# A transformer stack with ten weight slots for twelve, longer rings, recut loads and gates, and new orders on every engine

### What is the reference?

```python
for i in range(4):                                  # DIM 256, 16 heads of 64, MLP 1024
    h = _ln(x, ln1_g[i], ln1_b[i]); q, k, v = jnp.split(h @ w_qkv[i], 3, axis=-1)
    x = _mha(_heads(q), _heads(k), _heads(v)) @ w_sa_o[i] + b_sa_o[i] + x
    h = _ln(x, ln2_g[i], ln2_b[i]); q = h @ w_q[i]
    k, v = jnp.split(context @ w_kv[i], 2, axis=-1)  # context 375 x 192 per row
    x = _mha(_heads(q), _heads(k), _heads(v)) @ w_ca_o[i] + b_ca_o[i] + x
    h = _ln(x, ln3_g[i], ln3_b[i])
    x = jax.nn.gelu(h @ w_ff1[i] + b_ff1[i], approximate=False) @ w_ff2[i] + b_ff2[i] + x
tok = input_tokens @ W_proj + b_proj                 # the context again
attn = softmax(x @ tok.T / sqrt(256)); routed = attn @ tok
ps_n, in_n = _ln(x, g_state, beta_state), _ln(routed, g_input, beta_input)
u = sigmoid([ps_n, in_n] @ W_u + b_u); r = sigmoid([ps_n, in_n] @ W_r + b_r)
cand = tanh([r * ps_n, in_n] @ W_n + b_n)
out = _ln((1 - u) * x + u * cand, g_out, beta_out)
```

### What was edited?

The slot table goes from twelve to ten: ff_1 takes the slots of sa_q and ca_q, sa_o and ff_2 those of sa_v. The probability ring becomes eight long, the key ring seven. The first loads start with a context half and a value block in place of x, and ca_k.0 is the fifth weight block, where it was the seventh. In the routing layer, gain and offset of the input norm are applied by rows before the transpose (rc, rn) with rows loaded by an own DMA; after it ScalarE copies the high part and VectorE subtracts, in place of three VectorE steps. Each gate is cut into single-bank jobs by output half (m), and the third gate's last products are jobs of their own (gp). The new jobs ta hold the tanh, rp, um and ns the gate arithmetic by halves. The order lists of all five engines are new; only their ends and beginnings are given here.

```diff
--- before.py
+++ after.py
 FF_V = 0
 L1_V = FF_V + 8 * L
-NCOLS = L1_V + 12
+NCOLS = L1_V + 8
 
 ROW_G, ROW_B, ROW_OUT = range(3)
 
-SLOT = {"sa_q": 0, "ca_q": 0, "sa_k": 2, "ca_o": 2, "sa_v": 4, "ff_1": 4, "sa_o": 6, "ff_2": 6, "ca_k": 8, "ca_v": 10,
-        "l1_r": 0, "l1_n": 1, "l1_p": 10, "l1_u": 11}
-SLOTS = 12
+SLOT = {"sa_q": 0, "ca_q": 0, "ff_1": 0, "sa_k": 2, "ca_o": 2, "sa_v": 4, "sa_o": 4, "ff_2": 4, "ca_k": 6, "ca_v": 8,
+        "l1_p": 8, "l1_u": 9, "l1_r": 0, "l1_n": 1}
+SLOTS = 10
 STAGES = 2
 OWN_STAGE = 6
 
-K_RING, P_RING = 5, 5
+K_RING, P_RING = 7, 8
...
 PE_WORDS = (
-    "turn.0.1:0 turn.0.0:1 v.0.1.4:0 v.0.1.5:2 v.0.0.5:3 v.0.0.1:1 v.0.0.2:4 qk.0.0:5 qk.0.1:1 qk.0.2:3 qk.0.4:2 "
-    "qk.0.6:3 qk.0.3:4 qk.0.5:5 qk.0.7:4 ss.0.0:0 ss.0.1:4 sv.0.0.1:2 sv.0.1.0:3 ss.0.2:6 ss.0.3:0 k.0.0:2 k.0.1:3 "
-    "k.0.2:4 sv.0.0.0:5 st.0.0:6 st.0.1:2 sv.0.1.1:5 st.0.2:0 v.0.0.0:6 st.0.3:2 sp.0.0:7 sp.0.1:5 sp.0.2:0 sp.0.3:1 "
...
-    "tT.1.1:2 f.3.0:3 f.3.1:6 f.3.2:3 f.3.3:0 tk.0.0:3 y.3.2.0.0.4:6 y.3.2.0.4.8 y.3.2.1.0.4:3 xt.0:6 y.3.2.1.4.8 "
-    "s1.0:4 xt.1:2 tk.1.1:3 s1.1:2 t1.0:5 p1.0:3 t1.1:2 turn.12.1:4 turn.12.0:5 p1.1:2 it.0:3 gs.r.0:4 it.1:2 "
+    "v.0.0.2:0 v.0.0.0:1 v.0.1.4:2 v.0.0.4:3 v.0.1.5:4 v.0.0.3:5 turn.0.1:1 v.0.0.5:6 turn.0.0:3 v.0.0.1:7 k.0.0:6 "
+    "qk.0.3:3 qk.0.0:0 qk.0.2:1 qk.0.6:6 qk.0.4:3 qk.0.7:2 qk.0.1:3 qk.0.5:2 ss.0.0:0 ss.0.1:2 ss.0.2:4 sv.0.1.1:6 "
+    "sv.0.0.0:7 sv.0.1.0:6 ss.0.3:0 st.0.0:2 k.0.1:7 sv.0.0.1:6 k.0.2:2 st.0.1:4 k.0.3:3 sp.0.0:6 sp.0.1:4 v.0.1.0:5 "
...
+    "f.3.1:0 f.3.2:7 f.3.3:0 tk.1.0:4 y.3.2.0.0.4:7 y.3.2.0.4.8 y.3.2.1.0.4:0 xt.0:1 y.3.2.1.4.8 s1.0:1 xt.1:0 "
+    "tk.1.1:4 s1.1:0 t1.0:1 turn.12.0:5 p1.0:1 t1.1:0 turn.12.1:4 p1.1:5 gs.r.0.0:4 gs.u.1.0:0 gs.r.1.0:1 it.0:5 "
+    "gs.u.0.0:6 it.1:7 gs.r.1.2 gs.r.0.2 gs.u.0.2 gs.n.0.2:1 gs.n.1.2:7 gs.u.1.2 gp.0.0 gp.1.0 gp.0.1 gp.1.1 yt.0:6 "
+    "yt.1:7")
...
 ACT_WORDS = (
-    "wh.0.ca_v.0 warm.Exp.s ctx.1 turn.0.1 wh.0.ca_v.1 ctx.0 wh.0.sa_q.0 turn.0.0 wh.0.sa_k.0 wh.0.sa_k.1 "
...
-    "warm.Gelu.3 ot.3.1.3 wh.3.ff_2.0 turn.11.0 wh.3.ff_2.1 turn.11.1 f.3.0 tT.0.0 f.3.1 f.3.2 f.3.3 warm.Exp.3 "
-    "wh.4.l1_u.0 xt.0 tT.1.1 xt.1 s1.0 t1.0 s1.1 t1.1 turn.12.0 turn.12.1 gr gu gn")
+    "warm.Exp.s ctx.0 wh.0.ca_v.0 ctx.1 wh.0.ca_v.1 wh.0.sa_q.0 v.0.0.0 wh.0.sa_k.0 v.0.0.4 wh.0.ca_k.0 v.0.0.2 "
...
+    "wh.4.l1_u.0 turn.11.0 warm.Gelu.3 tT.1.0 turn.11.1 f.3.0 f.3.1 wh.4.l1_r.0 f.3.2 f.3.3 warm.Exp.3 tT.1.1 "
+    "wh.4.l1_n.0 xt.1 s1.0 t1.0 turn.12.0 s1.1 t1.1 turn.12.1 it.0 it.1 ta.r.1 ta.r.0 ta.u.0 ta.u.1 ta.n.0 ta.n.1")
...
 DVE_WORDS = (
-    "stat.0.0 stat.0.1 cen.0.1 norm.0.1 ctx.1 turn.0.1 cen.0.0 norm.0.0 wl.0.ca_v.1 ctx.0 turn.0.0 wl.0.sa_q.0 "
...
-    "tk.1.0 s1.0 stat.12.1 tk.1.1 cen.12.1 norm.12.0 s1.1 norm.12.1 rt.0 turn.12.0 turn.12.1 rt.1 rn.0 rn.1 it.0 "
-    "it.1 gr gu gn yt.1 yt.0 out.1 out.0")
+    "ctx.0 wl.0.ca_v.0 ctx.1 stat.0.1 wl.0.ca_v.1 stat.0.0 cen.0.1 cen.0.0 norm.0.1 norm.0.0 wl.0.sa_q.0 wl.0.sa_k.0 "
...
+    "g.3.0 tT.0.1 g.3.1 g.3.2 g.3.3 wl.4.l1_r.0 tk.0.0 res.12.0 tk.1.0 stat.12.0 xt.0 tk.0.1 res.12.1 s1.0 cen.12.0 "
+    "stat.12.1 ri.0 norm.12.0 s1.1 cen.12.1 tk.1.1 turn.12.0 ri.1 norm.12.1 rt.0 turn.12.1 rc.0 rt.1 rn.0 rc.1 rn.1 "
+    "it.0 it.1 rp.1 rp.0 um.0 um.1 ns.0 ns.1 yt.0 yt.1 out.0 out.1")
...
 POOL_WORDS = (
-    "bias.10.0 wl.3.ff_1.1 pow.11.0 pow.11.1 bias.11.0 wl.3.ff_2.0 wl.3.ff_2.1 bias.11.1 pow.12.0 wl.4.l1_u.0 "
-    "pow.12.1 rt.0 rt.1 out.1 out.0")
+    "bias.10.0 wl.3.ff_1.0 wl.3.ff_1.1 wl.3.ff_2.1 pow.11.0 wl.4.l1_p.0 pow.11.1 bias.11.0 wl.4.l1_u.0 bias.11.1 "
+    "pow.12.0 pow.12.1 rt.0 rt.1 wl.4.l1_n.0 out.0 out.1")
...
 SP_WORDS = (
-    "x w.0.ca_v.0 rows.0 ctx.1 w.0.ca_v.1 ctx.0 w.0.sa_q.0 w.0.sa_k.0 w.0.sa_k.1 w.0.sa_q.1 w.0.sa_v.0 w.0.sa_v.1 "
...
+    "ctx.0 w.0.ca_v.0 ctx.1 w.0.ca_v.1 x rows.0 w.0.sa_q.0 w.0.sa_k.0 w.0.ca_k.0 w.0.sa_k.1 w.0.sa_q.1 rows.1 cols "
...
+    "w.3.ff_1.1 w.3.ff_2.0 w.3.ff_2.1 w.4.l1_p.0 w.4.l1_u.0 w.4.l1_r.0 rows.12 w.4.l1_n.0 rin rows.13 store.0 "
...
-WIDE = ("ss", "st", "s", "t", "gs", "gn")
+WIDE = ("ss", "st", "s", "t")
...
+    RI = free[0:T, 6 * D:8 * D].rearrange("p (k d) -> p k d", k=2)
...
-    inT, nsT, rp, hh = kT[:, 0:2, :], kT[:, 2:4, :], kT[:, 4:6, :], kT[:, 6:8, :]
-    xkept = rT
+    xkept, nsT, rp, hh = kT[:, 0:2, :], kT[:, 2:4, :], kT[:, 4:6, :], kT[:, 6:8, :]
...
                 if kind == "x":
                     sp.dma_start(X[:, :, :].rearrange("p b d -> p (b d)"), x).then_inc(x_in, 16)
+                elif kind == "cols":
                     sp.dma_start(cols[:, :], cols_in).then_inc(cols_loaded, 16)
...
+                elif kind == "rin":
+                    sp.wait_ge(ready["p"], PE_NTH["p", L - 1, 2 * HP - 1])
+                    sp.dma_start(RI.rearrange("p k d -> p (k d)"),
+                                 rows_in[EVENTS + 1:EVENTS + 2, 0:2 * D].broadcast_to([T, 2 * D])).then_inc(in_rows, 16)
...
                 elif kind == "gs":
 
-                    _, which, rows = job
+                    _, which, m, rows = job
                     await_block(pe, L, "l1_" + which)
                     for b in range(B):
                         if rows == 0:
                             low_ready(L * PHASES, b)
                         else:
                             await_freed(pe, ("it", b))
+                    hs, ls = (hTh, hTl) if rows == 0 else (inTh, inTl)
+                    gate(o[:, 0:T2], "l1_" + which, m, hs, ls, rows, job in BANK, rows == 2 and which != "n") \
+                        .then_inc(ready[kind], 1)
+                elif kind == "gp":
+
+                    _, m, k = job
+                    pe.wait_ge(rp_split, DVE_NTH["rp", k])
+                    wh, wl = wblock("l1_n")
+                    cc = slice(k * D + m * 128, k * D + m * 128 + 128)
+                    three(o[:, 0:T2], wh[:, cc], wl[:, cc], rph[:, k, :], rpl[:, k, :], False, k == 1) \
+                        .then_inc(ready[kind], 1)
...
+                elif kind == "it":
+                    b = job[1]
+                    act.wait_ge(ready[kind], PE_NTH[job])
+                    copy(inTh[:, :, b * T:(b + 1) * T], o[:, 0:T2].rearrange("p (k t) -> p k t", k=2)).then_inc(in_high, 1)
+                elif kind == "ta":
+
+                    _, which, m = job
+                    if which == "n":
+                        act.wait_ge(ready["gp"], PE_NTH["gp", m, 1])
+                        nc.scalar.activation(cT[:, m, :], o[:, 0:T2], ACT.Tanh,
+                                             bias=cols[:, L1_V + 6 + m:L1_V + 7 + m]).then_inc(freeing(job), 1)
+                    else:
+                        dst, c0 = (rT, 2) if which == "r" else (uT, 0)
+                        act.wait_ge(ready["gs"], PE_NTH["gs", which, m, 2])
+                        nc.scalar.activation(dst[:, m, :], o[:, 0:T2], ACT.Tanh, bias=hcols[:, c0 + m:c0 + m + 1],
+                                             scale=0.5).then_inc(freeing(job), 1)
...
...
                 elif kind == "it":
-                    affine(job, inT, inTh, inTl, job[1], L1_V, L1_V + 2)
+                    b = job[1]
+                    tt = slice(b * T, (b + 1) * T)
+                    dve.wait_ge(in_high, ACT_NTH[job])
+                    nc.vector.tensor_tensor(inTl[:, :, tt], o[:, 0:T2].rearrange("p (k t) -> p k t", k=2),
+                                            inTh[:, :, tt].bitcast(F32), ALU.subtract).then_inc(freeing(job), 1)
...
+                elif kind == "ri":
+
+                    b = job[1]
+                    await_freed(dve, ("s1", b))
+                    nc.vector.reciprocal(rinv[:, b, 0:1], rs[:, b, 0:1]).then_inc(in_inverted, 1)
                 elif kind == "rt":
 
                     b = job[1]
-                    await_freed(dve, ("s1", b))
-                    r = rinv[:, b, 0:1]
-                    step(nc.vector.reciprocal(r, rs[:, b, 0:1]))
+                    dve.wait_ge(in_inverted, DVE_NTH["ri", b])
                     dve.wait_ge(ready["p1"], PE_NTH["p1", b])
-                    nc.vector.tensor_scalar(routed[:, b, :], ps[0:T, bank_of(("p1", b)), 0:D], r, None, ALU.mult) \
-                        .then_inc(freeing(("p1", b)), 1)
+                    nc.vector.tensor_scalar(routed[:, b, :], ps[0:T, bank_of(("p1", b)), 0:D], rinv[:, b, 0:1], None,
+                                            ALU.mult).then_inc(freeing(("p1", b)), 1)
                     await_freed(dve, ("p1", b))
-                    stats(routed[:, b, :], b, in_var)
+                    stats(routed[:, b, :], B + b, in_var)
+                elif kind == "rc":
+                    b = job[1]
+                    dve.wait_ge(in_rows, 16)
+                    nc.vector.scalar_tensor_tensor(routed[:, b, :], routed[:, b, :], mv[:, B + b, 0:1], RI[:, ROW_G, :],
+                                                   ALU.subtract, ALU.mult).then_inc(in_centred, 1)
                 elif kind == "rn":
```

(174 more changed lines are left out.)

### What did one profiled run look like?

The page is one execution under the profiler, slowest core; times in us unless marked ns, Lnnn a source line. Parts: engine busy times, 40 slices in busy tenths (PEclk is TensorE's granted clock), DMA queues, the critical chain, the costliest instruction groups (busy, mean ns, idle before and its releaser), DMA issues.

```text
span 549.7 us, 12531 instructions; the slowest of 8 cores (542.3 to 549.7 us)
## 1 busy us (share of the span) xinstructions
PE 508.9 (93%) x4260; PEld 439.4 (80%) x4260; DVE 397.7 (72%) x791; ACT 336.4 (61%) x880; POOL 144.4 (26%) x201
## 2 busy tenths in 40 slices
PE   0499999999999989999999999999999999999974
PEld 0398978788998878889988887789987878889863
DVE  1568868786758769885767788886558678894755
ACT  2439678874557738775639658784358467774401
POOL 2103030134032332323314216224532230235110
PEclk9999999999999989999999999999999999999968
DMA  6622553231343232411342233221332121240200
GB/s 182 227 78 78 148 176 112 86 106 72 91 144 110 79 115 78 136 49 39 124 166 77 77 107 98 97 78 69 99 123 79 39 78 40 78 135 2 68 0 17
DMA packets 14989, 51.59 MB, mean 94 GB/s; under 512 B 1792, under 2 KB 2016, under 8 KB 14928
## 3 DMA queue, kind: packets, MB, share of 16 engines
q1 hardware_dynamic: 14928, 50.80, 29.0%
HBM read 50.57 MB, written 0.23 MB: 92 GB/s over the span
## 4 chain that ended last, share of the span: by engine, by line
PE 74%; DVE 9%; ACT 5%; issue 5%; DMA 4%; POOL 1%; SPq 0%; DVEq 0%; POOLq 0%; ACTq 0%
PE ps L559 9%; PE ps L545 8%; PE ps L726 8%; PE ps L547 7%; PE ps L546 7%; PE ps L750 7%; PE ps L586 6%; PE ps L592 5%; PE ps L587 5%; ACT probs L854 3%; DMA values<-ctx_t 2%; PE ps L574 2%; PE ps L573 2%; DMA stage<-weights 2%; PE ps L672 2%
## 5 line engine op out<-in xcount | busy, mean ns | idle before, releaser
L521 POOL TENSOR_TENSOR w_low<-stage,w_high 128x256 fp32r<-128x256 f32 x136 | 104.1, 796 | 256.9 <-ACT w_high L845 249.6
L854 ACT ACTIVATE probs<-ps,minus_max 112x112 f32<-112x112 f32 (+1 forms) x258 | 116.5, 500 | 36.3 <-DVE minus_max L1080 29.5
L845 ACT ACTIVATE w_high<-stage 128x1024 fp32r<-128x1024 f32 x78 | 82.7, 1072 | 26.0 <-DMA stage<-weights 12.7
L1080 DVE TENSOR_REDUCE minus_max<-ps 112x2 f32<-112x750 f32 x64 | 58.3, 933 | 13.3 <-PE ps L726 12.5
L586 PE MATMUL ps<-hT_high,w_high 128*128 128x224 f32 x256 | 65.4, 280 | 2.6 <-ACT values L845 1.4
L559 PEld LDWEIGHTS ps<-ident,probs 112*125 112x125 f32 (+1 forms) x518 | 59.5, 175 | 10.1 <-issue 8.2
L559 PE MATMUL ps<-ident,probs 112*125 112x112 f32 (+1 forms) x518 | 64.6, 271 | 1.9 <-DVE probs L1091 0.8
L587 PE MATMUL ps<-hT_high,w_low 128*128 128x224 f32 x256 | 64.6, 277 | 0.0
L854 ACT ACTIVATION_READ_ACCUMULATOR probs<-ps,minus_max 112x1 f32 x258 | 61.6, 242 | 0.0
L1018 DVE TENSOR_TENSOR w_low<-stage,w_high 128x1024 fp32r<-128x1024 f32 x44 | 54.8, 1252 | 7.2 <-ACT w_high L845 7.0
L545 PE MATMUL ps<-w_high,g_high 128*112 128x256 f32 x192 | 55.2, 288 | 0.1
(11 more groups left out here) (137 smaller groups left out, 1082.7 us busy)
## 6 DMA issues: line engine op xcount, KB each, us to landing
stage<-weights SPq DMA_DIRECT2D x78, 512.0 KB, 3.6
event_rows<-rows SPq DMA_DIRECT2D x14, 384.0 KB, 4.7
probs<-weights SPq DMA_DIRECT2D x4, 512.0 KB, 10.8
values<-ctx_t SPq DMA_DIRECT2D x2, 376.0 KB, 10.9
values<-weights SPq DMA_DIRECT2D x1, 512.0 KB, 11.3
kT<-weights SPq DMA_DIRECT2D x1, 512.0 KB, 11.9
X<-x SPq DMA_DIRECT2D x1, 224.0 KB, 2.9
out<-values SPq DMA_DIRECT2D x2, 112.0 KB, 1.9
```

The source lines that it names most:

```text
L521: last = nc.gpsimd.tensor_tensor(WL[:, slot_of(n), cc], stages[stage_of(n)][:, cc], WH[:, slot_of(n), cc].bitcast(F32), ALU.subtract)
L845: return nc.scalar.activation(o, i, ACT.Copy)
L854: last = nc.scalar.activation(p, s, ACT.Exp, bias=least, scale=scale, accum_out=total)
```

### How long did it take before?

| what | before |
|---|---|
| time, median of 3 runs | 551.93 us |
| the profiled execution's own time | 551.43 us |
| its span, slowest core (core 3) | 549.7 us |
| span of the 8 cores | 542.3 to 549.7 us |
| TensorE (PE) busy | 508.9 us, 93% |
| VectorE (DVE) busy | 397.7 us, 72% |
| ScalarE (ACT) busy | 336.4 us, 61% |
| GpSimd (POOL) busy | 144.4 us, 26% |
| DMA moved | 51.59 MB, 94 GB/s |
| granted TensorE clock, by core | 0.984 to 0.993 |

### What happened to the run time?

Slower: a run takes 0.59% more time than it did.

The changed kernel took 555.48 us (median of 4 runs, 555.12 to 555.66) against 551.95 us for the kernel before (551.79 to 553.66): a ratio of 1.0059, 95% interval 1.0037 to 1.0081, so slower by 0.6%. The same file was timed three times more later, at 536.7, 536.7 and 537.5 us, with ratios of 0.9742, 0.9736 and 0.9711. Both results need explaining. Ratios, intervals and the ranges of experiments 2 and 6 leave out executions in which only some of the cores, a pair or the four of a die, ran at a lower mean clock than the rest.

A forecast was written before the change was run, and what follows sets the result against it. The prediction took TensorE to bound the kernel, with 7.2 us idle in the 490 us between head and tail. From 551.9 us it took 5 (head) and 3 (tail), added 1 (middle): 545 us, range 539.5 to 550.5.

The forecast's parts named there:

- 5 us gained in the head: Head: ctx.0 and ca_v.0 load first, split near 12 us; 6 us gained less about 1 in new waits.
- 3 in the tail: Tail: the 2.1 us GpSimd split of l1_u leaves the chain, VectorE does less before the gates; 3 us gained.
- 1 lost between: Middle: ten slots bring a burst of splits between feed-forward and next self-attention; 1 us lost over three layer changes.
- the step that failed first: Whole kernel: matmuls stay nearly the same, so time comes only from head, tail and 7.2 us of TensorE idling between.
- its strongest way to the slower side: Layer changes: late weight splits stall TensorE about 3 us at each of three, head's lead lost; 554 us, slower 0.13.
- 2 us for this projection: Head: the first qk job, near 30 us before, may come 2 us earlier, its blocks being split by then.
- 4.6 us for four more jobs: Head: eight v jobs and k.0.0 run ahead of the first qk job, where five did; 4.6 us moved into idle time.
- less 1: Head: about 1 us lost in new waits for sa_v and ca_k.1.

The follow-up runs named there:

- experiments 2 and 6: The kernel before with only the changed kernel's head: 550.2 to 554.1 us; the same with qk.0.0 moved to PSUM bank 0: 544.3 and 545.0 us.

### Why was the prediction wrong?

The prediction was 545 us, 7 us faster, by a sum of 5 us gained in the head, 3 in the tail and 1 lost between, all at full clock. The kernel took 555.5 us in its first timing, and 536.7, 536.7 and 537.5 us in three later timings of the same file. It missed on both sides, for different reasons.

**The main cause of the measured 555.5 us is the reduced clock.** In the first timing the granted clock on all eight cores was 0.8125 from about 20 us to about 180 us, and 1.00 from there to the tail. The same file at a whole clock took 536.7 us in its second timing, 18.8 us less. Cut at the ends of the attention and feed-forward blocks, the two traces differ by 18.7 us over the blocks up to self-attention 1, in which the reduced stretch lies, and by 0.6 us at most in a block behind it. In those 160 us TensorE issued 1208 matmuls in place of 1381, 12.5% fewer, with a busy share of 100%. The scores product (64 x 375) between 70 and 110 us took 577 ns on average in the first timing (the first line here) and 493 ns in the second (the line below it):

```profile
L735 PE MATMUL ps<-keys,qT 64*112 64x375 f32 x44 | 9.8, 577 | 0.0
```

```profile
L735 PE MATMUL ps<-keys,qT 64*112 64x375 f32 x64 | 11.7, 493 | 0.0
```

This is the step that failed first: the prediction said that the matmuls stay nearly the same, so that time can come only from the head, the tail and TensorE's idle time between them. It thereby took the same matmuls to last as long as before. The sum had no term for the clock, and neither had its strongest way to the slower side, which was a stall of late weight splits. That way did not come: TensorE waited 0.5 us for a GpSimd split in the changed kernel. I took the clock of the kernel before, 1.00 in every stretch between head and tail but one (0.97 from 200 to 260 us), for a property of the kernel. It can differ between executions of one file.

The Trainium skill, "TensorE: Matmul & The Clock Gate", Part 1, describes a peak-current limit that takes a whole die to 13/16 of the clock when several of its cores run dense matmuls, and holds while that load lasts. The value agrees: 13/16 is the recorded 0.8125, and the fall comes 19.3 to 20.0 us after each core's own start, on all cores of both dies. The duration does not: the clock came back at 180 us with TensorE as busy as before (334.4 of the next 340 us), and the traces of three later timings show the same load at 1.00 for some 500 us.

Whether the denser head makes such a fall likelier is not settled. Holding TensorE back 8 us at its start gave 545.4 us, a pause of up to 3.5 us inside its first run of products gave 540.8 us, both without the fall to 0.81. But the unedited kernel ran without it at 536.7 us as well, so neither wait can be said to have prevented anything. Two things on record point different ways. The kernel before with the new head alone, in two versions, had two or four cores at a mean clock near 0.93 in 8 of 16 executions, and the kernel before had cores at 0.86 to 0.96 in 2 of 38. But the changed kernel, which has the same head, had such cores in 1 of its 12 later executions. And of the four executions of the kernel before that stand beside the first timing (551.8 to 553.7 us) none was slowed, but three of them had been taken earlier. No run here brought the first timing's state back, and what set it off stays open.

**The head was right in kind and nearly in size.** The step said: the first context half and value block come first, products start near 12 us in place of 22, worth 5 us. They start at 9.2 to 10.0 us in the first timing and at 9.6 to 10.7 us in the second; in the kernel before it was 18.3 to 22.5 us, by core. The changed kernel's chain (second timing) waits on the block ca_v.0, not on the context:

```profile
1.53 6.24 DMA probs<-weights
...
7.86 1.07 ACT w_high L841
...
9.01 1.24 DVE w_low L1002
...
10.38 0.76 PE ps L554
```

The old kernel with this head alone ran 6.3 us faster (ratio 0.9885, two executions). Products start some 10 us earlier but the gain is only 6.3 us: the first self-attention projection, for which loads, splits and the first norm have to be there, starts at 23.1 us in the median of the cores (second timing) where it started at 28.8 us before, 5.7 us earlier. The sum's terms were sized otherwise: 2 us for this projection and 4.6 us for four more jobs done ahead of it (6.6 us, written as 6), less 1. Two of the four jobs came out of cross-attention 0, and with the head alone that block took 63.7 us where it had taken 63.8: moving them bought nothing there. That the head's total came out near 5 us is in part luck.

**The tail's 3 us did not come.** The step said that the GpSimd split of l1_u, 2.1 us in the chain, would move off the chain. It did, but the l1_n split took its place on GpSimd, and beside it runs the new job rc (L1172), which reads two tensors from SBUF. Timeline of the second timing, core 7, first VectorE and then GpSimd:

```profile
509.62 0.47 DVE L1172 SCALAR_TENSOR_TENSOR values<-values,mean_var 112x256 f32<-112x256 f32 x1
...
511.99 3.51 DVE L1172 SCALAR_TENSOR_TENSOR values<-values,mean_var 112x256 f32<-112x256 f32 x1
515.67 0.48 DVE L1178 SCALAR_TENSOR_TENSOR values<-values,rstd 112x256 f32<-112x256 f32 x1 [0.17 <-DVE values L1172]
```

```profile
511.71 0.77 POOL L517 TENSOR_TENSOR rstd<-var_eps,minus_half 112x1 f32<-112x1 f32 x1 [1.95 <-DVE var_eps L986]
512.45 2.77 POOL L530 TENSOR_TENSOR w_low<-stage,w_high 128x256 fp32r<-128x256 f32 x4
```

The same operation on the same shape takes 0.47 us for the first batch row, with no split beside it, and 3.51 us for the second. That one starts during the small GpSimd step ahead of the split and ends 0.3 us after the split does; it lasts 3.51 to 3.53 us on each of the eight cores. TensorE waits 3.0 us for what follows it:

```profile
PE ps L568 <- DVE values L1178: 3.0, 1, 3.0
```

From the last residual addition to the end the kernel before took 31.8 to 33.4 us by core, 32.8 in the median, and the changed kernel 32.8 to 34.1 us, 33.5 in the median. A wait of 3 us replaced one of 2.1 us, and whatever else the tail saved did not make up for it. The Trainium skill, "GPSIMD Engine Reference", section 8, says that GpSimd shares its SBUF interfaces with VectorE and contends with its instructions that have two SBUF inputs. The trace agrees: rc has two, and did not end before the split had ended.

**Of the sum's own terms the middle was the largest miss.** The step said: TensorE idles only 7.2 us in 490, ten slots cost a burst of splits, 1 us lost. Measured, the whole change is worth 551.2 - 536.7 = 14.5 us at a whole clock, of which the head is 6.3 and the tail nothing. So some 8 us came from the orders, rings and slots together; the blocks behind self-attention 0 sum to 8.5 us less (medians of the cores, second timing against before). They lie in the cross-attention blocks of layers 0 to 2, shorter by 6.1, 4.8 and 5.9 us, and in two of the feed-forward blocks, shorter by 0.8 and 0.6 us; the self-attention blocks of layers 1 to 3 are longer by 2.5, 4.4 and 2.5 us, where key jobs now run ahead (seven ahead of a layer's first scores, where five did). Part of this is work that only moved: by the order lists, cross-attention 1 and 2 hold nine key jobs each where they held twelve, and self-attention 1 to 3 hold seven, seven and six where they held one, none and three. The saving is what is left of the sum. With the head alone and the old orders, cross-attention 0 still took 63.7 us, against 57.7 us in the changed kernel, so what shortened it came with the rest of the change.

The error was to bound the middle's gain by the idle time in one busy row. The idle time did not fall at all. From 30 us to some 30 us before the end TensorE idled 7.2 us before (the first row here, core 3) and 7.4 us in the second timing (the row below it, core 7):

```profile
30.00:520.00 490.00, 482.83 (x4133) 417.61 (x4131) 369.55 (x720) 321.82 (x854) 133.58 (x178) 1.00 0.29 93
```

```profile
30.00:504.00 474.00, 466.64 (x4057) 406.10 (x4056) 361.84 (x710) 314.27 (x845) 139.69 (x187) 1.00 0.30 95
```

What fell is time counted as busy. Over the whole span it went from 508.9 us before to 503.8 us in the second timing, each on the slowest core, at the same 4260 matmuls. A small part of that is the clock again: on four cores of the kernel before, its slowest among them, the clock stood at 1.2 GHz (0.5) for 3.4 us near 200 us, on core 3 behind 2 us in which TensorE was busy 0.6 us. Cross-attention 1 took 63.2 to 63.4 us on these four and 61.6 to 61.7 us on the others, and the second timing of the changed kernel has no such fall. Kernel before, core 3:

```profile
202.00:203.00 1.00, 1.00 (x7) 1.00 (x6) 0.00 (x0) 0.75 (x2) 0.00 (x0) 0.50 0.87 303
```

Which of the three (orders, rings, slots) carries the 8 us was not tried.

### What carries over to other kernels?

When a dense kernel on all cores comes out slower, look at the granted clock by core before any wait, and time the same file again beside whatever experiment is meant to explain it: here the run that settled the matter was the one without an edit. An experiment that restores a lost time proves its cause only if the unedited kernel, in the same timing, still loses it. A busy share is no ceiling on what a new order can give, and a split moved to GpSimd can cost more than it took where VectorE reads two SBUF tensors beside it, as 2.1 us in the chain became 3.0 us here.

### What did the runs show of the hardware?

The clock has a level of 0.8125 beside the full 2.4 GHz and the half, 1.2 GHz. In the changed kernel's first timing it held on all eight cores for 159.6 to 160.6 us and was left with TensorE as busy as before. It cost 12.5% of the matmuls issued in that stretch, less than the 18.75% that the clock lost. A pass of 512 columns went from 0.23 to 0.26 us.

A pause of 2.1 to 3.5 us in TensorE's first run of products was followed by 3.4 to 6.8 us at 1.2 GHz on six of the eight cores.

A VectorE operation with two SBUF inputs (112 x 256, fp32) took 3.51 us in place of 0.47 us while four GpSimd subtractions of 128 x 256 ran (2.77 us in all), and ended 0.3 us after they did.
